# Another order of SyncE's loads, moves and store in the graph stage

## The edit

In SyncE's body, `load_near(1, a)` goes from the second place to the place behind both groups of layer 0's moves, and `load_near(0, n)` goes between these two groups. The load of `m_res` thereby stands directly behind `load_m`. The waits, the sizes and the number of DMAs stay as they are, and so do the lists of the other engines.

```diff
             def body(i, a, f, e, n):
                 if n is not None:
                     load_m(n)
-                if a is not None:
-                    load_near(1, a)
-                if n is not None:
-                    load_near(0, n)
                 if e is not None:
                     sp.wait_ge(g_summed.sem, g_summed.upto(e - 1))
                     sp.wait_ge(consts, 1)
                     sp.dma_start(m_res[:, :, :], in_steps[e]).then_inc(res_loaded.sem, 16)
                 if a is not None:
                     move_itself(0, a, 0)
+                if n is not None:
+                    load_near(0, n)
+                if a is not None:
                     move_itself(0, a, 1)
+                    load_near(1, a)
                 if f is not None:
                     move_itself(1, f, 0)
                     move_itself(1, f, 1)
```

## The computation

```python
u = einsum('bid,bjd->bij', h, h) / sqrt(384)
delta = softmax(u) * adj
attn = delta / (sum(delta, -1) + 1e-10)
hl, hs, hr = h @ Wl.T + bl, h @ Ws.T + bs, h @ Wr.T + br
ctx = (attn * upper) @ hl + diag(attn)[..., None] * hs + (attn * lower) @ hr
h = relu(layernorm(ctx) * ln_w + ln_b)          # two such layers, 0 and 1
# at the end: x = layernorm(x + h)
```

## Where the time went without the edit

| | |
|---|---|
| Median of 3 runs | 2496.45 us (2492.58 to 2497.95) |
| Profiled execution, its own time | 2494.02 us |
| Span of the profile | 2492.0 us |
| TensorE (PE) busy | 2315.0 us, 93% |
| VectorE (DVE) busy | 1544.6 us, 62% |
| ScalarE (ACT) busy | 1167.8 us, 47% |
| GpSimd (POOL) busy | 653.7 us, 26% |
| `g_acc<-g_itself`, 256 DMAs, issue to landing | 2.7 us |

### Profiler output for the unedited kernel

How to read it: one execution, slowest core, us unless ns; L and a number is a source line. 1 busy time by engine, 2 the same in 40 slices (tenths; PEclk the granted TensorE clock), 3 DMA queues, 4 the chain that set the end, 5 groups by cost and what they waited for, 6 DMA issues and landing times. The chain is left out here.

```text
span 2492.0 us, 59668 instructions
## 1 busy us (share of the span) xinstructions
PE 2315.0 (93%) x20416; PEld 2164.9 (87%) x20416; DVE 1544.6 (62%) x3521; ACT 1167.8 (47%) x2812; POOL 653.7 (26%) x868
## 2 busy tenths in 40 slices
PE   5999999999999999999999957999999999899995
PEld 5999999999999999999999957787887787777784
DVE  5666566675665656656566544666666666666664
ACT  5555555556555565555555532333333333333332
POOL 1112121121121211212112111344443333443343
PEclk8999999999999999999999978999999999999997
DMA  5011110111111111111011022222222222222222
GB/s 177 20 37 33 31 36 27 37 33 31 31 31 37 33 31 30 33 37 33 24 37 33 24 79 69 59 77 68 67 67 68 72 78 69 67 70 67 70 71 59
DMA packets 118084, 127.83 MB, mean 51 GB/s; under 512 B 36128, under 2 KB 114336, under 8 KB 117792
## 3 DMA queue, kind: packets, MB, share of 16 engines
q1 hardware_dynamic: 118048, 127.37, 17.6%
HBM read 70.44 MB, written 25.17 MB: 38 GB/s over the span
## 5 line engine op out<-in xcount | busy, mean ns | idle before, releaser
L1107 PE MATMUL g_banks<-g_w_hi,g_hT_hi 128*128 128x384 f32 x1152 | 407.9, 354 | 18.2 <-issue 12.3
L730 DVE SCALAR_TENSOR_TENSOR gate<-tanh,half 128x256 f32<-128x256 f32 x384 | 163.5, 426 | 380.8 <-ACT tanh L566 376.8
L1107 PE MATMUL g_banks<-g_w_lo,g_hT_hi 128*128 128x384 f32 x1152 | 392.0, 340 | 0.0
L1107 PE MATMUL g_banks<-g_w_hi,g_hT_lo 128*128 128x384 f32 x1152 | 391.7, 340 | 0.0
L330 PE MATMUL hidden<-x1T_hi,w_hi 128*128 128x256 f32 x1152 | 348.6, 303 | 2.1 <-DVE x1T_lo L722 2.1
L564 ACT ACTIVATE half<-hidden,col 128x256 f32<-128x256 f32 x384 | 182.5, 475 | 343.5 <-PE hidden L330 343.5
L330 PE MATMUL hidden<-x1T_lo,w_hi 128*128 128x256 f32 x1152 | 324.8, 282 | 0.0
L330 PE MATMUL hidden<-x1T_hi,w_lo 128*128 128x256 f32 x1152 | 323.8, 281 | 0.0
L828 POOL TENSOR_SCALAR power<-power 128x2 f32<-128x2 f32 x64 | 14.2, 221 | 1083.9 <-ACT squares L552 1083.9
L456 PE MATMUL y<-w_hi,h_hi 128*128 128x384 f32 x768 | 262.4, 342 | 0.0
L456 PE MATMUL y<-w_hi,h_lo 128*128 128x384 f32 x768 | 259.5, 338 | 0.0
(11 more groups left out here) (137 smaller groups left out, 5389.4 us busy)
## 6 DMA issues: line engine op xcount, KB each, us to landing
g_acc<-g_itself SPq DMA_DIRECT2D x256, 96.0 KB, 2.7
xT_in<-in_xT SPq DMA_DIRECT2D x32, 384.0 KB, 3.2
x_in<-in_x SPq DMA_DIRECT2D x32, 384.0 KB, 3.1
mid<-normed SPq DMA_DIRECT2D x32, 384.0 KB, 2.5
g_m_in<-mid SPq DMA_DIRECT2D x32, 384.0 KB, 3.3
g_m_res<-mid SPq DMA_DIRECT2D x32, 384.0 KB, 4.0
out<-g_result SPq DMA_DIRECT2D x32, 384.0 KB, 2.5
scratch<-scratch SPq DMA_DIRECT2D x128, 50.0 KB, 1.9
```

Of the source, the lines that this page charges most:

```text
L730: dve.scalar_tensor_tensor(out=gate[:, c % 2, :], in0=tanh[:, c % 2, :], scalar=1.0, in1=half[:, c % 2, :], op0=ALU.add, op1=ALU.mult).the ...
L1107: mm = pe.matmul(banks[:, 3 + n % 3, 0:D], x[:, k, t * P:(t + 1) * P], w[:, r + k, :], start=(q == 0), stop=(q == len(terms) - 1))
```

## Forecast, written ahead of the run

TensorE was taken to bound the graph stage, with holes: 76 us idle plus 29 us of lowered clock in 800 us, about 3.9 us a step. Taking 3.5 us in 30 steps, 105 us, gave 2391 us, range 2368 to 2426 us.

## Measured

New time over old: 0.9518, so faster.

The changed kernel takes 2376.32 us (median of 4 runs, 2373.78 to 2377.63); the kernel before, run beside it, took 2497.2 us. The ratio is 0.9518, with a 95% interval of 0.9502 to 0.9535: faster by 4.8%, or 120.9 us. The forecast was 2391 us, the range 2368 to 2426 us.

The account below looks back on a forecast made before the run.

Parts of the forecast that it names:

- What bounds the kernel: Graph stage: TensorE sets the time but idles 2.90 us before layer 1's context matmuls, VectorE's sum waiting 4.76 us for moves.
- The moves land before the context is ready: Layer 0's moves, put ahead of the load, land by about 1901.7; VectorE's sum starts some 4.7 us earlier.
- No wait for the delayed load: Layer 1's load of near, now later in SyncE's queue, is wanted only half a step later; no wait expected.
- the way to a slower kernel: Layer 1's near lands too late and stalls VectorE 1 us each step: about 2530 us; chance of slower 0.02.
- The size: Graph stage: of about 3.9 us lost per step, 3.5 us comes back in 30 steps, 105 us.
- this discount: Only 3.5 of 3.9 us a step taken: layer 1's moves await the last bias, VectorE follows closer behind TensorE.
- the prediction's sum for the clock: TensorE's granted clock in the graph stage, 0.96 against 1.00 in the attention stage, costs 29 us over 800 us.

## Review

### Why the prediction was right, and where it was too small

The main cause of the 120.9 us is one load at the head of SyncE's in-order queue. It waited there for layer 1's attention, and layer 0's moves behind it could not be issued, although VectorE had added their last bias 6.6 us earlier in the step looked at. With only this load moved behind the moves the kernel took 2374.84 us against 2497.58 us before; with this load left in front and the rest of the change made it took 2495.18 us.

- **What bounds the kernel.** The prediction said that TensorE sets the time and had a hole in each step, because VectorE's sum waited for the moves and so gave layer 1's side late. This held: when the moves landed in time, TensorE was busy for 700 of 700 us in the graph stage, where it had been busy for 723.86 of 800 us.
- **The moves land before the context is ready.** This held. In the step looked at, the last of them was issued by 1904.13 us, the context matmuls began at 1908.33 us, and VectorE's sum followed at 1910.12 us with no wait; before, it had waited 4.76 us.
- **No wait for the delayed load.** This held: VectorE shows no wait for `near` of layer 1 after the change, so the way to a slower kernel, 1 us lost in each step, did not open. The reason given for it was off, on the safe side: the load was said to be wanted half a step later, and it is wanted a whole step later. It was issued at 1907.78 us, and the attention that reads it began at 1933.16 us, in steps of 25.81 us.
- **The size.** Here the prediction was too cautious. It read from the profile a loss of 3.9 us a step (76 us idle and 29 us of lowered clock in 800 us) and took only 3.5 us of it, in 30 steps, 105 us, because layer 1's moves still wait for the last bias and VectorE would follow closer behind TensorE. The step that failed is this discount: a step fell from 29.88 to 25.81 us, by 4.07 us, and 29 steps make 118.0 us. The closeness cost nothing, as TensorE's products cover it. With the second group of layer 0's moves held back behind the load, VectorE waited 0.92 us again, TensorE still showed no idle time, and the kernel took 2380.12 us, 4 us more than the full change.
- **Two parts of the gain.** Idle time was 67.7 us in the 700 us between 1600 and 2300 us before (632.26 us busy), 2.9 us for each of 23.4 steps. The rest of the 4.07 us, 1.2 us, is clock, and it was not paid in every step. The prediction looked at a step in which, behind a hole of 2.90 us, the granted clock stood at 0.50, the lower of the two levels (1.2 GHz), and 16 matmuls took 2.84 us in place of 1.52 us. Of the 24 holes between 1600 and 2300 us, 18 were followed by such a fall and 6 were not (1.95 us of idle time with it, 2.75 us without). So 1.2 us is an average, an estimate of some 1.6 us in three steps of four; the prediction's sum for the clock came out near because it took the clock from the mean of 800 us (0.96). The Trainium skill states in "Advanced Engine Details and Errata", section "Clock Domains", that TensorE's array clock is gated to 1.2 GHz when the engine is idle. The trace agrees with its 0.50 behind the hole of 2.90 us; behind 6 of the 24 holes, and behind idle times of 0.34 and 0.87 us, it shows 1.00.
- **The clock's share comes back before the idle time is gone.** With that load left in front but the other two loads put behind the moves, TensorE still sat idle 0.34 us ahead of layer 1's context and 0.87 us ahead of the next products, yet the clock stayed at 1.00 and the kernel took 2415.02 us. So 82.6 us of the gain can be had by moves that come 2.5 us earlier, about half of the 4.76 us that they were late; the clock's 1.2 us a step is in it whole.

In that last run VectorE's wait fell by 2.55 us, and two things make that up. The moves were issued 1.30 us earlier against the context that they serve, and they landed 1.26 us sooner after the last issue (1.58 us in place of 2.84 us, from its end to VectorE's start). The sooner landing goes with the loads in front: layer 0's moves took 3.3 us from issue to landing right behind two loads of `near` (64 KB each) and the load of `m_res` (384 KB), and 2.1 us right behind one load of `near`; in that same kernel two of layer 1's moves, now right behind `near` and `m_res`, took 3.2 us. So one small load in front does not slow them. Whether `m_res` does it alone, or only together with a small load, stays open; no run parts the two.

### What to carry to other kernels

In an in-order queue of DMA issues, sort by when each wait ends, not by when the data is wanted: a prefetch whose buffer comes free late belongs behind the short moves that the current step needs, as long as it still lands before its own use. Where the engine that sets the time runs dry, add to the idle time in the profile what the lowered clock costs behind it, as a mean over many steps and not from one, and count the sum whole when the change removes the wait with room to spare. A full reorder isn't needed to know which line matters: look for the queue's longest wait and move that one.

### What the runs showed of the hardware

- The granted clock was 0.50 for the 2.8 us behind a hole of 2.90 us and was back at 0.99 in the 3.9 us behind that, which cost 1.32 us on top of the hole. It was not so behind every hole of that size: of 24 in the kernel before (1.95 to 3.04 us) 18 were followed by a fall, among them the one of 1.95 us, and 6 were not, among them one of 2.75 us. Behind idle times of 0.34 to 0.41 us ahead of the same matmuls, one in each step with the other two loads put behind the moves, and of 0.87 us right after one of them, it stayed at 1.00.
- In the steps looked at, a move of 64 x 384 values between partitions took 2.8 to 3.4 us from issue to landing right behind one or two loads of 64 KB and one of 384 KB from the same queue, and 2.0 to 2.2 us right behind one load of 64 KB alone.
- A busy share of 700 of 700 us does not say that nothing is lost: with the second group of moves held back a step took 25.93 us in place of 25.81 us at the same share, and the loss showed as a wait of TensorE's weight loads, 0.2 us a step.
